# Layer 0's weighted one-hots: one vector operation per block from PSUM, in place of a comparison for eight blocks and ScalarE's weighting

## What was changed

VectorE makes each block's weighted one-hot in one `tensor_scalar`: the counting row in PSUM is compared with the block's source value of each partition and the result is multiplied by the weight of that partition. It does so eight blocks ahead of TensorE, behind the adds of each step. ScalarE's `weigh` and the semaphore between the two are gone. The three tiles and their size stay.

```diff
-            def weigh(j):
-                if j % EB == 0:
-                    act.wait_ge(s_eq, j // EB + 1)
-                h = hot[j // EB % 3][:, j % EB, :]
-                act.activation(h, h, ACT.Identity, scale=recw[:, j:j + 1]).then_inc(s_hot, 1)
...
-            for j in range(4):
-                weigh(j)
             for j in range(EBLK):
-                if j + 4 < EBLK:
-                    weigh(j + 4)
...
-            def equal(b):
-                past(dve, s_sum, (b - 2) * EB)
-                dve.wait_ge(s_rec, group_of(b * EB) + 1)
-                dve.tensor_tensor(hot[b % 3][:, :, :], count_of(late_bank)[:, 0:P].unsqueeze(1).to_broadcast([P, EB, P]),
-                                  recsrc[:, b * EB:(b + 1) * EB].unsqueeze(2).to_broadcast([P, EB, P]), ALU.is_equal).then_inc(s_eq, 1)
+            def onehot_of(j):
+                past(dve, s_sum, j - 3 * EB + 1)
+                if j in GBLK0:
+                    dve.wait_ge(s_rec, GBLK0.index(j) + 1)
+                dve.tensor_scalar(hot[j // EB % 3][:, j % EB, :], count_of(late_bank)[:, 0:P], recsrc[:, j:j + 1], recw[:, j:j + 1],
+                                  ALU.is_equal, ALU.mult).then_inc(s_hot, 1)
...
-            equal(0)
+            for j in range(AHEAD):
+                onehot_of(j)
...
-                if j % EB == 0 and j + EB < EBLK:
-                    equal(j // EB + 1)
+                if j + AHEAD < EBLK:
+                    onehot_of(j + AHEAD)
```

More of the change, by code:

```diff
@@ L353, in phase_graph0 @@
     s_store = m.sems("g0", "store0 store1")
-    s_eq, s_hot, s_sum, s_add, s_issue = m.sems("g0", "eq hot sum add issue")
+    s_hot, s_sum, s_add, s_issue = m.sems("g0", "hot sum add issue")
     s_row = m.sems("g0", " ".join(f"row{u}" for u in range(RING)))
@@ L363, in phase_graph0 @@
     PART = 5
+    AHEAD = 8
     CHUNKS = 7
```

## The program it belongs to

```python
support = jnp.concatenate([AC, AD_plus_BC], axis=1)
vals = support[edge_col] * edge_w[:, None]
output = jax.ops.segment_sum(vals, edge_row, num_segments=N)
```

## Baseline

| | before |
|---|---|
| median of 3 runs | 1880.01 us (1878.31 to 1882.28) |
| profiled execution | 1876.29 us, its span 1874.6 us |
| TensorE matmuls busy | 1545.3 us (82%) |
| VectorE busy | 1043.0 us (56%) |
| ScalarE busy | 824.7 us (44%) |
| GpSimd busy | 753.0 us (40%) |
| ScalarE weighting, 488 instructions | 158.7 us |
| mean granted TensorE clock | 0.909 |

### Profiler output for the unedited kernel

The page is one execution under the profiler, slowest core; times in us unless marked ns, Lnnn a source line. Parts: engine busy times, 40 slices in busy tenths (PEclk is TensorE's granted clock), DMA queues, the critical chain, the costliest instruction groups (busy, mean ns, idle before and its releaser), DMA issues. The chain is left out here.

```text
span 1874.6 us, 29708 instructions
## 1 busy us (share of the span) xinstructions
PE 1545.3 (82%) x8773; PEld 1313.1 (70%) x8774; DVE 1043.0 (56%) x2351; ACT 824.7 (44%) x2495; POOL 753.0 (40%) x920
## 2 busy tenths in 40 slices
PE   4869689976997988665799999999499679967993
PEld 3747566755776876445699999999366479966882
DVE  6877776678887555577432323232386656342222
ACT  4339368844777667640122323232145166531110
POOL 1477756555666677600233333333000630003551
PEclk9979899988999999965799999999799789988997
DMA  4133522252336633506211111111474322213444
GB/s 149 51 93 106 95 74 86 84 79 68 96 96 176 188 107 105 90 19 211 64 34 36 34 34 35 34 37 34 133 194 125 72 75 79 87 72 115 142 148 166
DMA packets 98111, 174.32 MB, mean 93 GB/s; under 512 B 22595, under 2 KB 67248, under 8 KB 97747
## 3 DMA queue, kind: packets, MB, share of 16 engines
q0 software_dynamic: 37040, 101.47, 20.6%
q1 hardware_dynamic: 59724, 70.30, 11.5%
q10 hardware_dynamic: 1238, 1.23, 0.2%
HBM read 136.87 MB, written 37.91 MB: 93 GB/s over the span
## 5 line engine op out<-in xcount | busy, mean ns | idle before, releaser
L509 POOL DMA_INDIRECT g_rows<-support,g_idx x488 | 468.1, 959 | 242.3 <-issue 124.4
L981 PE MATMUL banks<-g_rows,g_hot 128*128 128x256 f32 x976 | 292.3, 416 | 95.0 <-DVE g_acc L737 52.2
L981 PEld LDWEIGHTS banks<-g_rows,g_hot 128*128 128x128 f32 x976 | 179.8, 204 | 163.1 <-issue 114.9
L737 DVE TENSOR_TENSOR g_acc<-g_acc,banks 128x256 f32 x488 | 204.3, 419 | 136.8 <-PE banks L981 85.5
L1296 ACT ACTIVATE ex_hs<-banks,ex_b 128x128 f32<-128x128 f32 x456 | 123.8, 383 | 324.3 <-PE banks L1220 324.3
L1220 PEld LDWEIGHTS banks<-ex_xt,ex_w 128*128 128x128 f32 x1824 | 214.4, 193 | 4.7 <-issue 0.9
L1220 PE MATMUL banks<-ex_xt,ex_w 128*128 128x128 f32 x1824 | 215.0, 277 | 1.2 <-DVE ex_xt L1309 1.2
L1360 PE MATMUL banks<-ffn_w,ex_hs 128*128 x912 | 206.1, 379 | 0.0
L551 ACT ACTIVATE g_hot<-g_hot,g_recw 128x128 f32<-128x128 f32 x488 | 158.7, 392 | 86.0 <-DVE g_hot L731 85.9
L1360 PEld LDWEIGHTS banks<-ffn_w,ex_hs 128*128 128x128 f32 x912 | 168.9, 190 | 20.6
L937 PE MATMUL banks<-ffn_w 128*128 128x272 f32 (+1 forms) x640 | 162.7, 399 | 20.0 <-ACT ffn_w L561 19.7
(11 more groups left out here) (398 smaller groups left out, 2519.3 us busy)
## 6 DMA issues: line engine op xcount, KB each, us to landing
ffn_w<-in_f_w SPq DMA_DIRECT2D x16, 1024.0 KB, 11.9
hidden<-ar_ht SPq DMA_DIRECT2D x25, 512.0 KB, 2.6
f_wd<-in_f_wd SPq DMA_DIRECT2D x8, 1024.0 KB, 7.5
g_rows<-support,g_idx POOLq DMA_INDIRECT x488, 2.8
cp_y<-results SPq DMA_DIRECT2D x10, 512.0 KB, 6.7
graph<-cp_gr SPq DMA_DIRECT2D x25, 130.0 KB, 2.4
support<-g_td SPq DMA_DIRECT2D x25, 128.0 KB, 1.7
normed<-rt_xs SPq DMA_DIRECT2D x25, 128.0 KB, 1.7
```

The source lines that it names most:

```text
L509: pool.indirect_dma_start(out=rows[j % RING][:, :], out_offset=None, in_=d.support, in_offset=bass.IndirectOffsetOnAxis(ap=idx[:, j:j + 1] ...
L737: dve.tensor_tensor(a, a, out_bank[j % 6].unsqueeze(1), ALU.add).then_inc(s_add, 1)
L981: pe.matmul(out_bank[j % 6], hot[j // EB % 3][:, j % EB, :], rows[j % RING][:, :], start=True, stop=True).then_inc(s_sum, 1)
```

## Forecast, written ahead of the run

The prediction took VectorE to set the pace from 440 to 600 us, with a lesser loss in the three ranking stretches and a small gain after 600 us: 13 + 6 - 4 = 15 us, so 1895 us, range 1876 to 1909.

## Measured

The kernel after the change took 1899.9 us (median of four runs, 1894.99 to 1903.5), the one before 1881.14 us beside it (four runs, 1878.31 to 1882.77): a ratio of 1.01, with an interval of 1.0072 to 1.0127, so it is slower by some 19 us.

What follows compares the result with a forecast made beforehand.

Steps and rivals of the forecast that it cites:

- VectorE is the bound from 440 to 600 us: Edge loop of layer 0: VectorE, 140.8 busy of 160 us, sets the pace; 107 blocks x 127 ns cost 13.6 us.
- The price of the operation, 279 ns: Each of 488 new VectorE operations taken at 279 ns: 136 us for 74 us, 62 us more.
- The gap of 40 ns after each added operation: Edge loop: 427 more VectorE instructions, each with some 40 ns before the next; up to 4 us from 440 to 600 us.
- The idle time that takes work up, some 5 us: From 440 to 600 us, VectorE's idle time was to absorb some 5 us of the added work and gaps.
- the term of 13 us: Loss counted for 440 to 600 us: 13.6 us of work, up to 4 of gaps, less some 5 of idle time.
- The three stretches with ranking, 6 us: 84 to 120, 200 to 240, 400 to 440 us: VectorE 84 to 89% busy, 77 blocks, 9.8 us, 6 counted.
- 3 to 5 us gained after 600 us: After 600 us: fewer TensorE and weight-load waits for ScalarE's one-hots, mostly hidden by gathers and matmuls; 3 to 5 us gained.
- The rival, that ScalarE was the delay in TensorE's queue and most of 35 us of waits would come back: Edge loop: ScalarE's 159 us delay TensorE; most of 35 us returns, ending at 1868 us; faster by over 0.2%: 0.17.
- The forecast of 15 us: Whole change: 13 + 6 - 4 = 15 us slower, so 1895 us; slower by over 0.2% given 0.73.

Runs made afterwards that it cites:

- The version with two inputs from SBUF: Kernel before without ScalarE's weighting; VectorE compares eight blocks in one operation, weights eight in a second: 1912.0 us, 35 us over the kernel before.

## Afterwards

### Why the prediction was right, and where it missed

The change moved the weighting of the one-hots from ScalarE to VectorE, one operation for each of the 488 blocks, and took 1899.9 us against 1881.14 us. The main cause: VectorE's queue sets the pace in a part of the edge loop, and the change puts 80 us more work on it. With ScalarE's weighting simply left out, the kernel took 1877.4 us beside 1877.25 us, so ScalarE's release gave nothing. With the new vector operation cut from 404 to 343 ns, by leaving out the multiplication and its per-partition value, the kernel was 8.4 us slower than before in place of 18.8 us.

- **That VectorE is the bound from 440 to 600 us, and that added work is paid there: right.** In blocks 240 to 336 of the loop (455 to 592 us before), 10.8 of the 14.1 us were lost that the loop had lost by its last gather. With 5.6 us of VectorE work taken out of these blocks 5.3 us came back, and VectorE's idle time in them stayed at 10.8 to 10.9 us.
- **The price of the operation, 279 ns: the term that was mis-sized.** It was taken from an operation whose tensor lies in SBUF, with one per-partition value. The new one reads its tensor from PSUM, has two such values, and shows 404 ns. With the second value and its multiplication left out it took 343 ns, 61 less; with the tensor in SBUF 340 ns, 64 less. Together these are the 125 ns that were missing. Which part of the 61 ns is the value's and which the multiplication's was not separated.
- **The gap of 40 ns after each added operation: not found.** In a row, a new operation starts every 320 ns, as each span overlaps the next by some 80 ns. VectorE's busy time grew by 79.7 us, where the forecast had 62 us of work and, by 427 gaps of 40 ns, 17 us more. That 79 is so close to 79.7 is luck: a price that was too low and a gap in place of an overlap cancelled.
- **The idle time that takes work up, some 5 us: the right size in the tightest part, too small around it.** In blocks 240 to 336 VectorE's work grew by 14.6 us and its idle time fell by 3.7 us, from 14.6 to 10.9. Over the 107 blocks whose gathers started between 440 and 600 us in the kernel before, its work grew by 15.6 us, its idle time fell by 7.2 us (19.1 to 11.9), and the time grew by 8.3 us; the forecast had 13.6 us of work, up to 4 us of gaps, and 13 us of time. Over the wider blocks 224 to 352 (197 us before, 207 us after) the work grew by 20.2 us, from 167.96 to 188.16, and the time by 10 us. So the term of 13 us came out at 8.3 to 10.8 us, by where its ends are set. That a bound stretch had 12% of idle time, most of it with no wait named, was visible in its busy time.
- **The three stretches with ranking, 6 us: somewhat less.** By block 240, behind the last of them, the change had lost 4.2 us since the first block. It lost 2.5 us in blocks 16 to 48 and 2.2 us in 96 to 128, which reach beyond the first two stretches, and 0.3 us in 208 to 240.
- **3 to 5 us gained after 600 us: hardly found.** From block 336 on the change gained 1.1 us. With ScalarE's weighting left out altogether, this part of the loop was not shorter either (0.5 us longer). TensorE's waits for the one-hots there stayed, 9.7 for 12.7 us and 17.3 for 22.6 us in the weight loads, with VectorE as their cause. The gathers set the pace: one every 1.25 us in both kernels, 65 from 640 to 720 us.
- **The rival, that ScalarE was the delay in TensorE's queue and most of 35 us of waits would come back: refuted** by the kernel with ScalarE's weighting left out and nothing in its place, 1877.4 us beside 1877.25 us.
- **What stays open.** The forecast of 15 us was worked out for the loop alone, which is 14.1 us behind at its last gather; the end of the profiled run is 18.7 us behind. Up to the work between the layers it is 15.2 us; in that work another 3.1 us are lost (its first loads' use starts at 1349.5 and 1364.7 us, the attention behind it at 1510.1 and 1528.4 us). TensorE's granted clock goes some way with such differences. In the first half of that work it was 0.94 before and 0.92 after, with 76.7 and 80.0 us. The run without ScalarE's weighting lost 2.6 us in the same work, in its second half, which took 86.6 us at a clock of 0.80, against 83.9 us at 0.84 before. The version that compares with a copy of the counting row in SBUF won time: its attention stage took 154.2 us at a clock of 1.00, against 159.0 us at 0.97. So a few us of each profiled run are the clock's, outside the loop and not by the work that was moved. Why the clock fell in one and not in another stays open, and it does not explain all: the version with one per-partition value took 76.0 us for the first half of the work between the layers at 0.92, the clock of the change.

The grouping of the work counts as well. The same 488 operations made eight in a row took 1909.99 us, 33 us over the kernel before, with VectorE about as busy (1126.4 us for 1122.7). So the spreading in the change hid part of the price of its operation: it is 14 us better than the same work in lumps, each by the distance to its own kernel before.

### What to carry to other kernels

When work moves onto an engine, cost its operation from a row with the same memories, the same number of per-partition values and of arithmetic steps, since here these took it from 279 to 404 ns, and ask in each stretch which engine's queue is full: of 28 us of VectorE work, the 5.6 us within 96 blocks were worth 5.3 us of time, and the 23 us in all the rest 3 us. An engine with many waits on it, as ScalarE here with 47 us of TensorE's and its weight loads', need not be on the path; leaving its work out is a cheap test. Where an in-order queue feeds others, spread the work over the steps, as one lump of 2.6 us cost more than one long operation per step did.

### What the runs showed of the hardware

- A VectorE `tensor_scalar` of 128x128 f32 took 404 ns from PSUM with a comparison and a multiplication by two per-partition values, 343 ns with the comparison alone and one value, and 340 ns (median) from SBUF with both. Eight in a row from PSUM with both took 2.64 us.
- Reading SBUF has a price when GpSimd is issuing gathers: the operation's mean was 360 ns against a median of 340, and single ones took up to 574 ns, while the gathers kept 960 ns. The slow ones go with the gathers: of the 64 that took 400 ns or more, 63 began 0.42 to 0.59 us after the start of a gather. The version with two inputs from SBUF did it the other way round: its own mean was 1225 ns, near the 1217 of the comparison, and 31 gathers that overlapped it were stretched, 1.76 us for one at 708.35 us and up to 1.97 us, 16.7 us in all over 0.95 us each. That the 574 ns come from the same ports was not isolated.
- VectorE's spans overlap: eight spans of 400 ns fill 2.64 us, with 0.32 us from one start to the next. A sum of spans overstates its work, and its busy time is to be used.
- The same attention stage took 154.2 us in a run in which TensorE's granted clock was 1.00 throughout, and 159.0 us where it was 0.97.
